# Other products between pairs of scores and logits, and turned maxima read by ScalarE, in a cross-attention kernel with a scan

## The edit

It puts the blocks of other products (projections, transposes, setup, first values) in a new order on TensorE, so that one stands between any two pairs of scores or logits where there are enough of them; the lists `pairs` and `singles` follow that order. ScalarE, not VectorE, copies the turned maxima and the transposed first output out of PSUM. ScalarE's two exponentials of a pair are separate calls, with others between them. The first projection stands ahead of the last two logits. GpSimd adds the bias row to the first block of the residual separately from the rest.

```diff
--- before.py
+++ after.py
@@ -208,12 +208,9 @@
                 eng.wait_ge(s, value)
 
 
-        pairs = []
-        for s in range(B):
-            pairs += [("scores", s, 0)]
-            pairs += [("logits", s - 1, 1)] if s else []
-            pairs += [("scores", s, 1), ("logits", s, 0)]
-        pairs += [("logits", B - 1, 1)]
+        pairs = [("scores", 0, 0), ("scores", 0, 1), ("logits", 0, 0), ("scores", 1, 0), ("logits", 0, 1), ("scores", 1, 1),
+                 ("logits", 1, 0), ("scores", 2, 0), ("logits", 1, 1), ("scores", 2, 1), ("logits", 2, 0), ("logits", 2, 1),
+                 ("scores", 3, 0), ("scores", 3, 1), ("logits", 3, 0), ("logits", 3, 1)]
 
         def unit_number(what, s, g, u):
             return 2 * pairs.index((what, s, g)) + u
@@ -224,17 +221,16 @@
 
 
         singles = [("context", 0), ("x", 0), ("keys", 0), ("queries", 0), ("values", 0), ("context", 1), ("keys", 1), ("x", 1),
-                   ("turned", 0), ("queries", 1),
-                   ("context", 2), ("values", 1), ("x", 2), ("turned", 1), ("keys", 2), ("setup", 0), ("queries", 2),
-                   ("context", 3), ("values", 2), ("turned", 2), ("x", 3), ("keys", 3), ("setup", 1), ("turned", 3),
-                   ("queries", 3),
-                   ("first", 3), ("values", 3), ("turned", 4), ("setup", 2), ("firstT", 3), ("first values", 0),
-                   ("turned", 5), ("turned", 6), ("turned", 7)]
-        in_second = singles.index(("turned", 5))
+                   ("turned", 0), ("queries", 1), ("context", 2), ("values", 1), ("turned", 1), ("x", 2), ("keys", 2),
+                   ("context", 3), ("queries", 2), ("turned", 2), ("values", 2), ("x", 3), ("keys", 3), ("turned", 3),
+                   ("queries", 3), ("values", 3), ("turned", 4), ("first", 3), ("setup", 0), ("turned", 5),
+                   ("first values", 0), ("firstT", 3), ("turned", 6), ("setup", 1), ("turned", 7), ("setup", 2)]
 
         def bank_number(what, n):
-            i = singles.index((what, n))
-            return i % 2 if i < in_second else 1
+
+            if (what, n) == ("setup", 2):
+                return 1
+            return singles.index((what, n)) % 2
 
         def bank_of(what, n):
             return bank[bank_number(what, n)]
@@ -249,7 +245,8 @@
 
             return {"context": (cT_done, n + 1), "x": (xT_done, n + 1), "keys": (k_done, n + 1), "queries": (q_done, n + 1),
                     "values": (v_done, n + 1), "turned": (turned_done, n + 1), "setup": (setup_done, n + 1),
-                    "first": (first_exp, 1), "firstT": (firstT_done, 1)}[what]
+                    "first": (first_exp, 1), "firstT": (firstT_done, 1),
+                    "first values": (o_done, 1)}[what]
 
         last_parts = [(slice(0, H // 2), out_bank[(NK - 1) % 2][:, 0:H // 2]), (slice(H // 2, H), turn_bank[:, 0])]
 
@@ -316,8 +313,9 @@
 
             pool.wait_ge(setup_done, 2)
             pool.wait_ge(resid_in, 16 * B)
-            pool.tensor_tensor(resid[:], resid[:], bo[:].unsqueeze(1).broadcast_to([P, NK, H]), ALU.add)\
-                .then_inc(resid_pre, 1)
+            for first, last in ((0, 1), (1, NK)):
+                pool.tensor_tensor(resid[:, first:last], resid[:, first:last],
+                                   bo[:].unsqueeze(1).broadcast_to([P, last - first, H]), ALU.add).then_inc(resid_pre, 1)
 
             for k in range(NK):
                 pool.wait_ge(stats2_done, k + 1)
@@ -373,11 +371,19 @@
                                           bank_of("values", b)[:, c].rearrange("p (h d) -> p h d", d=HD), ACT.Identity)
                 last.then_inc(v_done, 1)
 
-            def exponentials(s, g):
-                for u in range(2):
-                    act.wait_ge(logit_psum[u], 2 * (2 * s + g) + 2)
-                    act.activation(probs_exp[s][:, NJ * g + 2 * u:NJ * g + 2 * u + 2].rearrange("p j c t -> p (j c) t"),
-                                   unit_of("logits", s, g, u)[:], ACT.Exp, scale=SCALE).then_inc(exp_done, 1)
+            def exponentials(s, g, u):
+                act.wait_ge(logit_psum[u], 2 * (2 * s + g) + 2)
+                act.activation(probs_exp[s][:, NJ * g + 2 * u:NJ * g + 2 * u + 2].rearrange("p j c t -> p (j c) t"),
+                               unit_of("logits", s, g, u)[:], ACT.Exp, scale=SCALE).then_inc(exp_done, 1)
+
+            def keep_maxima(s, g):
+                act.wait_ge(turned_psum, 2 * s + g + 1)
+
+                act.activation(neg_maxT[s % 2][:, g], bank_of("turned", 2 * s + g)[:, 0], ACT.Identity).then_inc(turned_done, 1)
+
+            def turn_first():
+                act.wait_ge(oT_psum, 1)
+                act.activation(oT_first[:], turn_bank, ACT.Identity).then_inc(oT_done, 1)
 
             def setup_input():
                 act.wait_ge(setup_psum, 1)
@@ -407,28 +413,46 @@
             context(1)
             keys(1)
             states(1)
+            keep_maxima(0, 0)
             queries(1)
+            exponentials(0, 0, 0)
             context(2)
             keep_values(1)
-            exponentials(0, 0)
+            keep_maxima(0, 1)
+            exponentials(0, 0, 1)
             states(2)
             keys(2)
-            setup_input()
+            exponentials(0, 1, 0)
+            context(3)
             queries(2)
-            context(3)
-            exponentials(0, 1)
+            keep_maxima(1, 0)
+            exponentials(0, 1, 1)
             keep_values(2)
             states(3)
+            exponentials(1, 0, 0)
             keys(3)
-            exponentials(1, 0)
+            keep_maxima(1, 1)
+            exponentials(1, 0, 1)
             queries(3)
-            exponentials(1, 1)
+            exponentials(1, 1, 0)
+            exponentials(1, 1, 1)
+            keep_values(3)
+            keep_maxima(2, 0)
+            setup_input()
             first_exponentials()
-            keep_values(3)
+            exponentials(2, 0, 0)
+            keep_maxima(2, 1)
+            exponentials(2, 0, 1)
             keep_first()
-            for s in range(2, B):
-                exponentials(s, 0)
-                exponentials(s, 1)
+            exponentials(2, 1, 0)
+            exponentials(2, 1, 1)
+            turn_first()
+            keep_maxima(3, 0)
+            exponentials(3, 0, 0)
+            keep_maxima(3, 1)
+            exponentials(3, 0, 1)
+            exponentials(3, 1, 0)
+            exponentials(3, 1, 1)
 
 
             for t in range(1, T):
@@ -472,11 +496,6 @@
                 dve.tensor_reduce(neg_max[:, g, :, 2 * HD * u:2 * HD * u + 2 * HD:HD].rearrange("p c j -> p j c"),
                                   unit_of("scores", s, g, u)[:].rearrange("p (j c) t -> p j c t", c=NC),
                                   AX.X, ALU.max, negate=True).then_inc(max_done, 1)
-
-            def keep_maxima(s, g):
-
-                dve.wait_ge(turned_psum, 2 * s + g + 1)
-                dve.tensor_copy(neg_maxT[s % 2][:, g], bank_of("turned", 2 * s + g)[:, 0]).then_inc(turned_done, 1)
 
             def normalise(src, first, rstd, done):
                 dve.wait_ge(rstd, 1)
@@ -512,10 +531,6 @@
                 dve.tensor_tensor(o_sb[:], values_v[:, :, 0:HD], rinv[:].unsqueeze(2).broadcast_to([P, NH, HD]),
                                   ALU.mult).then_inc(o_done, 1)
 
-            def turn_first():
-                dve.wait_ge(oT_psum, 1)
-                dve.tensor_copy(oT_first[:], turn_bank).then_inc(oT_done, 1)
-
             def divide(k):
                 dve.wait_ge(later_psum, B * k)
                 dve.reciprocal(rinv[:], values_v[:, :, HD]).then_inc(later_rinv, 1)
@@ -549,40 +564,31 @@
             maximum(0, 0, 0)
             maximum(0, 0, 1)
             state_statistics(2)
-            keep_maxima(0, 0)
             maximum(0, 1, 0)
             maximum(0, 1, 1)
             context_statistics(3)
-            keep_maxima(0, 1)
             state_statistics(3)
             maximum(1, 0, 0)
             maximum(1, 0, 1)
-            keep_maxima(1, 0)
             maximum(1, 1, 0)
             maximum(1, 1, 1)
+            maximum(2, 0, 0)
+            maximum(2, 0, 1)
+            maximum(2, 1, 0)
+            first_maximum()
+            maximum(2, 1, 1)
             setup_rows()
-            keep_maxima(1, 1)
-            maximum(2, 0, 0)
-            first_maximum()
-            maximum(2, 0, 1)
-            keep_maxima(2, 0)
+            maximum(3, 0, 0)
             setup_shift()
-            maximum(2, 1, 0)
-            maximum(2, 1, 1)
-            keep_maxima(2, 1)
-            maximum(3, 0, 0)
+            divide_first()
             maximum(3, 0, 1)
-            keep_maxima(3, 0)
             maximum(3, 1, 0)
             maximum(3, 1, 1)
-            divide_first()
-            keep_maxima(3, 1)
-            turn_first()
 
             def make_rows(k):
 
                 dve.wait_ge(y_psum, B * (k + 1))
-                dve.wait_ge(resid_pre, 1)
```

(57 more changed lines are left out.)

## The program it belongs to

```python
# x, ctx: (32, 256, 256); program_probs: (32, 256, 64); 8 heads of 32; S = 64
residual = builder_state
x = _layernorm(builder_state, g1, beta1)
base_n = _layernorm(base_state, g1, beta1)
x = residual + _mha(x, base_n, W_qkv, b_qkv, W_o, b_o)     # softmax(q k / sqrt(32)) v
residual = x
xn = _layernorm(x, g2, beta2)
U = (xn @ W_in.T + b_in) @ Bmat
def step(s, u_t):
    s = jax.nn.silu(s @ A.T) + u_t
    return (s, s)
_, states = jax.lax.scan(step, zeros, U.transpose(1, 0, 2))
x = residual + jnp.einsum('tbs,sh->bth', states, Cmat)
mod = program_probs.mean(axis=1) @ W_prog.T + b_prog
return x + mod[:, None, :]
```

## The kernel as it stood

| | us |
|---|---|
| median of 3 runs | 224.48 (224.12 to 224.98) |
| the profiled execution's own time | 224.77 |
| its span, the slowest of 8 cores (core 4) | 222.6 |
| spans of all cores | 216.0 to 222.6 |
| mean granted TensorE clock of the cores | 0.958 (core 4) to 0.987 (core 6) |
| PE busy on core 4 | 202.2 (91%) |
| ACT busy, DVE busy, POOL busy on core 4 | 79.3, 68.1, 36.2 |

### Its profile

The page is one execution under the profiler, slowest core; times in us unless marked ns, Lnnn a source line. Parts: engine busy times, 40 slices in busy tenths (PEclk is TensorE's granted clock), DMA queues, the critical chain, the costliest instruction groups (busy, mean ns, idle before and its releaser), DMA issues.

```text
span 222.6 us, 8208 instructions; the slowest of 8 cores (216.0 to 222.6 us)
## 1 busy us (share of the span) xinstructions
PE 202.2 (91%) x3746; PEld 126.7 (57%) x3746; DVE 68.1 (31%) x181; ACT 79.3 (36%) x317; POOL 36.2 (16%) x44
## 2 busy tenths in 40 slices
PE   7499887889985897899999999999999999999992
PEld 7377566667664675465655654655555555443221
DVE  0655471424545253132222311321312312210000
ACT  2022464464443335233333333333333333333330
POOL 2249828004300002001020020010100200200000
PEclk9859999999998579999999999999999999999998
DMA  4899200000000000000000000000100000000000
GB/s 112 239 318 216 67 1 0 3 1 0 3 3 0 3 0 3 3 3 3 16 16 3 26 3 3 28 3 3 29 3 4 26 3 6 24 3 13 15 0 24
DMA packets 5682, 6.85 MB, mean 31 GB/s; under 512 B 464, under 2 KB 5136, under 8 KB 5648
## 3 DMA queue, kind: packets, MB, share of 16 engines
q1 hardware_dynamic: 5232, 5.81, 9.7%
q10 hardware_dynamic: 416, 0.52, 0.9%
HBM read 5.28 MB, written 1.05 MB: 28 GB/s over the span
## 4 chain that ended last, share of the span: by engine, by line
PE 83%; ACT 5%; DVE 4%; DMA 3%; issue 2%; POOL 0%; DVEq 0%; ACTq 0%
PE unit L850 31%; PE unit L1068 11%; PE bank L799 5%; PE unit L724 5%; PE unit L705 4%; PE bank L673 4%; PE bank L863 4%; PE unit L887 4%; PE bank L683 3%; ACT probs_exp L379 3%; DMA c_in<-in_ctx 3%; PE unit L898 2%; PE bank L843 2%; DVE neg_max L472 2%; PE bank L691 2%
## 5 line engine op out<-in xcount | busy, mean ns | idle before, releaser
L850 PE MATMUL unit<-packed 128*32 128x192 f32 (+3 forms) x510 | 111.5, 313 | 0.0
L436 ACT ACTIVATE yu<-unit 64x4 f32<-64x4 f32 x255 | 43.6, 171 | 86.8 <-PE unit L1068 86.8
L1068 PEld LDWEIGHTS unit<-yu,packed 128*32 128x32 f32 x1020 | 36.8, 108 | 58.7 <-ACT yu L436 50.1
L1068 PE MATMUL unit<-yu,packed 128*32 128x4 f32 x1020 | 59.1, 183 | 0.6 <-DVE yu L603 0.6
L850 PEld LDWEIGHTS unit<-packed 128*32 128x32 f32 x510 | 42.6, 110 | 0.0
L799 PE MATMUL bank<-v_aug,probs_exp 128*32 128x33 f32 x896 | 31.6, 202 | 0.0
L472 DVE TENSOR_REDUCE neg_max<-unit 128x4 f32<-128x1024 f32 x16 | 18.9, 1221 | 20.6 <-PE unit L705 20.6
L324 POOL TENSOR_TENSOR rstd<-rstd,minus_half 128x1 f32<-128x1 f32 x8 | 4.4, 555 | 121.7 <-DVE rstd L593 121.7
L379 ACT ACTIVATE probs_exp<-unit 128x1024 f32<-128x1024 f32 x16 | 15.5, 1021 | 19.2 <-PE unit L728 19.2
L799 PEld LDWEIGHTS bank<-v_aug,probs_exp 128*32 128x32 f32 x896 | 19.7, 110 | 0.3 <-issue 0.2
L724 PE MATMUL unit<-qT,kT 32*128 32x256 f32 x128 | 12.0, 462 | 2.7 <-DVE neg_max L472 2.7
(11 more groups left out here) (114 smaller groups left out, 203.5 us busy)
## 6 DMA issues: line engine op xcount, KB each, us to landing
c_in<-in_ctx SPq DMA_DIRECT2D x4, 256.0 KB, 9.5
resid<-in_x SPq DMA_DIRECT2D x4, 256.0 KB, 9.6
out<-out_sb SPq DMA_DIRECT2D x8, 128.0 KB
x_in<-in_x SPq DMA_DIRECT2D x3, 256.0 KB, 10.0
packed<-in_pack SPq DMA_DIRECT2D x1, 736.0 KB, 11.9
wkv<-in_wkvT SPq DMA_DIRECT2D x1, 512.0 KB, 9.3
x_in<-in_x ACTq DMA_DIRECT2D x1, 256.0 KB, 6.3
wq<-in_wqT ACTq DMA_DIRECT2D x1, 256.0 KB, 7.8
```

The costliest lines, as they stand in the source:

```text
L436: act.activation(yu[0:S, t // TO, :, t % TO], z_bank, ACT.Silu).then_inc(y_ready, 1)
L850: pe.matmul(clock_bank[:, 0:columns], aT2[:, 0:HD], woT[:, 0, 0:columns], start=True, stop=True, tile_position=(0, P - HD))
L1068: z = pe.matmul(z_bank[HD * i:HD * i + HD], aT2[:, HD * i:HD * i + HD], yu[:, (t - 1) // TO, :, (t - 1) % TO], start=True, stop=True, tile ...
```

## Measured

New time over old: 0.939, so faster.

The changed kernel takes 211.5 us (median of 4 runs) where the kernel before takes 224.65 us (4 runs): a ratio of 0.939, 95% interval 0.931 to 0.947. The spans of the profiled execution are 204.4 to 209.5 us, where they were 216.0 to 222.6 us. One run of the four, with half of its cores at a clock of about 0.83, took 221.3 us and is left out of the ratio.

The account below looks back on a forecast made before the run. The bound was how early the slowest core starts its first scan step. Filled idle time and the earlier projection, less the early loss, gave 3 to 3.5 us, plus some 0.5 us from the clock: 220.7 us, between 217.5 and 224.2.

Parts of the forecast that it names:

- The early part loses setup blocks that filled gaps there, and ScalarE can block on a maximum that comes late: about 1 us back.: Early in the stage ahead of the scan: setup blocks leaving and ScalarE blocking on late maxima would cost about 1 us.
- 2 to 2.5 us of idle time filled by spreading setup and first values through the late turns.: Late in the stage ahead of the scan: setup blocks and first values would fill 2 to 2.5 us of TensorE's idle time.
- About 2 us more: End of that stage: one or both last logits would run beside the serial normalisation, gaining about 2 us.
- Some 0.5 us in the mean: Slowest core, over 5 us at half clock: fuller turns may shorten this, by some 0.5 us in the mean.
- The strongest way to the other side: Copies wait behind ScalarE's exponentials, a division delays a maximum: 0.3 us more per pair, low clock stays, 226 us; slower: 0.11.
- The other half of that way: On VectorE the first division holds up a maximum; with the waiting copies, each pair pays a further 0.3 us.

## Afterwards

### Why the prediction had the direction right and the size wrong

The prediction was 220.7 us, between 217.5 and 224.2 us, for a kernel that took 224.5 us; the measured time is 211.5 us. The main cause of the gain is the new order on TensorE: with a block of other products between nearly all pairs of scores or logits, VectorE's maxima and ScalarE's readings are mostly done by the time TensorE needs their tiles. Its idle time in the stage from the first scores to the first scan step fell from 12.0 to 2.9 us, and this stage from 66.5 to 56.3 us at full clock. With only the early part of that order put back to the old one, the stage took 62.1 us and the kernel 216.8 us: about half of the 10.2 us is the early part. The other gain is the clock, which no longer fell within the stage: 3.45 us on the core that was slowest before.

- **"The early part loses setup blocks that filled gaps there, and ScalarE can block on a maximum that comes late: about 1 us back."** This is the step that failed, and by the most. Before, TensorE was busy for 34.6 of the 40 us from 20 to 60 us on core 3; after, for 39.3 of them on core 7. So 4.8 us of idle time went in the early part alone. The prediction took its gaps as filled by the setup blocks and read only the last pairs. But the gaps there had causes of their own that the same change removes. Logits stood 0.6 or 1.1 us of work behind the scores whose 1.24 us maximum had to free their tile, and the key projection of the third sequence, keys(2), followed in the tile of the transposed states, which ScalarE read only after 1.94 us of exponentials: TensorE waited 2.24 us there. After, logits follow scores by 1.9 us or more of other products in this part, and keys(2) follows a turned maximum in its tile. Put back to its old order alone, the early part cost 5.8 us, of which about 1 us belongs to the mixture of the two orders in that kernel. So it gave some 5 us where 1 us of loss was expected. The rows of these 40 us, before on core 3 and after on core 7, give the length and then TensorE's busy time:

```profile
20.00:60.00 40.00, 34.58 (x314) 26.22 (x307) 18.44 (x33) 19.33 (x39) 17.46 (x14) 1.00 0.10 20
```

```profile
20.00:60.00 40.00, 39.34 (x436) 30.20 (x434) 18.44 (x32) 26.08 (x54) 13.89 (x14) 1.00 0.10 21
```

- **2 to 2.5 us of idle time filled by spreading setup and first values through the late turns.** Right in mechanism and size as far as it was tried: with the three setup blocks back in their early places, the stage grew by 2.35 us, and late scores waited 1.2 us for an exponential. The first values were not moved back.
- **"About 2 us more" for the projection ahead of the last logits.** Right in size, and in mechanism for half of it: with the projection behind them the stage grew by 2.15 us. TensorE waited 1.1 us of this for the normalised rows, as predicted. Another 0.8 us was logits waiting for a maximum, since the projection had also filled that turn. The 2.35, 2.15 and 5.8 us sum to 10.3 us, beside the 10.2 us gained. That is a consistency only, since the three were not put back together and about 1 us of the 5.8 us belongs to the mixed order.
- **"Some 0.5 us in the mean" back from the clock.** Mis-sized. On the slowest core of before, TensorE's clock was at 0.50 from about 71 to 81 us, and the stage took 69.9 us there beside 66.5 us on a core at full clock. After, no core's clock fell within the stage. Since the metric is the slowest core, this counts in full: 3.45 us. Even the mean of the stage over all eight cores was 68.9 us, 2.5 us above that of full clock.
- **The strongest way to the other side**, copies of maxima waiting behind exponentials on ScalarE, did not end it, but it is a real cost. With both exponentials of each pair taken together, everything else as changed, the stage took 59.6 us, 3.3 us more, and one wait of 2.0 us was for such a copy, where the changed kernel waits 1.0 us. So TensorE's new order needs them apart. The losses named above already fill the 10.2 us, so these 3.3 us can't all come on top; how far they overlap was not tried. The other half of that way, the first division ahead of a maximum on VectorE, is there too: TensorE waited 0.5 us for that maximum.
- **The copies' own move** is nearly nothing: with them on VectorE again the kernel took 211.1 us, no more than the 211.5 us as changed, and the stage 57.0 us, 0.7 us more. VectorE had stood 9.2 us in front of its copies before, but it had time for that. Moved to ScalarE without the new order, they gave 226.7 us, ratio 1.011 (0.9998 to 1.023).

One copy of a turned maximum, 128 x 256 out of PSUM, as the changed kernel (ScalarE, core 7) and then the kernel before (VectorE, core 3) have it:

```profile
L382 ACT ACTIVATE neg_maxT<-bank 128x256 fp32r<-128x256 f32 x8 | 3.1, 386 | 0.6 <-PE bank L721 0.5
```

```profile
L479 DVE CAST neg_maxT<-bank 128x256 fp32r<-128x256 f32 x8 | 3.4, 425 | 9.3 <-PE bank L715 9.2
```

The Trainium skill, page "VectorE: DVE Perf Modes", section "The TRN2 errata — SBUF-src ops pay a fixed extra latency per instruction", has a table of clocks and cycles; the estimates worked out from it for a copy of 256 elements out of PSUM are 357 ns on ScalarE and 392 ns on VectorE. The traces agree in the order and the small difference, at 386 and 425 ns. Eight copies at 39 ns each are 0.3 us, which cannot be the gain.

The Trainium skill, page "Perfetto Trace Analysis", section Optimization Strategy, says to look for the gaps on the engine that bounds a regime and for what each waits on. That reading, done for the whole stage and not for its last 20 us, would have shown the 12.0 us of idle time.

What stays open: why the clock fell where it did. The kernel before and the one with the copies alone on ScalarE had it fall within the stage; with the exponentials taken together it fell on three cores of eight. With only the early order put back it fell on none, though TensorE was idle for 8.1 us of that stage, more than the 5.8 us with the exponentials together. No run isolated this. Nor is it shown why TensorE's busy time in the stage fell by 1.0 us for the same products.

### What to carry to other kernels

Where an in-order engine alternates with its readers, measure its idle time over the whole stage before pricing a reordering, and not only at the turns that catch the eye; a block of independent work longer than the reader's time (here 1.9 us or more behind a maximum of 1.24 us) should stand in every turn. Order each reader's list as the producer's, with long readings taken apart, and look at what precedes each tile in its rotation: a short product can wait for a tile whose reader stands behind a long one. Where the slowest core sets the time, a clock that falls on some cores only is counted in full.

### What the runs showed of the hardware

- The stage is nearly the same on all eight cores while the clock holds: 56.2 to 56.3 us in the changed kernel. What is left of the spread in spans, 204.4 to 209.5 us, comes from the start: the first scores began at 15.3 to 20.4 us, latest on the core with 6.8 us at half clock there.
- A low clock of 10.2 us cost the slowest core 3.45 us. Core 7 of the same run, with as long a low clock, had a stage of 69.95 us; core 6, with 3.4 us of it, one of 67.6 us, 1.1 us above the 66.46 us at full clock. Its row from 70.8 to 81 us, before, core 4:

```profile
70.80:81.00 10.20, 8.98 (x130) 7.04 (x130) 4.95 (x7) 1.94 (x2) 0.00 (x0) 0.50 0.01 2
```

TensorE is busy for 9.0 of 10.2 us here and at half of its clock. Over the whole stage it was busy for 3.95 us more than core 3 at full clock (58.38 and 54.43 us) and idle for 0.5 us less: a small part of the slower products took time in which core 3 was waiting.
